# The filters' low parts move from GpSimd to VectorE in a convolution and local attention kernel

**Trace summary.** How to read it: one execution, slowest core, us unless ns; L and a number is a source line. 1 busy time by engine, 2 the same in 40 slices (tenths; PEclk the granted TensorE clock), 3 DMA queues, 4 the chain that set the end, 5 groups by cost and what they waited for, 6 DMA issues and landing times.

```text
span 881.6 us, 13971 instructions
## 1 busy us (share of the span) xinstructions
PE 811.9 (92%) x5084; PEld 768.3 (87%) x5084; DVE 648.2 (74%) x864; ACT 376.3 (43%) x647; POOL 360.1 (41%) x276
## 2 busy tenths in 40 slices
PE   4988998999999999999999999999979889996796
PEld 4987987999999998999999999999978867775685
DVE  4786898887698688769868876986466667128796
ACT  1332212344334434433443443344246688116397
POOL 3757587375267147526714752672210010005300
PEclk9999999999999999999999999999979989999999
DMA  9920414985995898689588869658299986011498
GB/s 263 372 93 1 87 37 116 218 221 136 214 198 140 234 163 219 164 186 197 141 233 164 218 158 192 155 135 240 59 241 275 263 301 273 0 50 46 164 426 365
DMA packets 249932, 162.18 MB, mean 184 GB/s; under 512 B 191833, under 2 KB 232778, under 8 KB 247178
## 3 DMA queue, kind: packets, MB, share of 16 engines
q1 hardware_dynamic: 241162, 144.52, 62.4%
q10 hardware_dynamic: 8704, 16.78, 6.4%
HBM read 99.48 MB, written 56.36 MB: 177 GB/s over the span
## 4 chain that ended last, share of the span: by engine, by line
PE 67%; DVE 13%; issue 6%; POOL 4%; DMA 4%; ACT 3%; SPq 1%; ACTq 0%; DVEq 0%; POOLq 0%
PE ps L1082 18%; PE ps L1084 18%; PE ps L1083 18%; PE ps L1152 4%; PE ps L1168 3%; PE ps L1200 3%; DVE whole L1462 2%; POOL xbuf L775 2%; DVE wsum L1435 2%; DVE wpart L1435 2%; POOL ring L764 2%; PE ps L1107 1%; DMA w1raw<-in_L_conv_w 1%; DVE logit L1542 1%; DVE y L1766 1%
## 5 line engine op out<-in xcount | busy, mean ns | idle before, releaser
L764 POOL TENSOR_TENSOR ring<-whole,ring 128x576 fp32r<-128x576 f32 x112 | 182.0, 1628 | 263.3 <-ACT ring L856 263.3
L1082 PE MATMUL ps<-w_hi,ring 128*128 128x336 f32 x832 | 276.6, 332 | 11.1 <-DVE me L1542 4.6
L1084 PE MATMUL ps<-w_hi,ring 128*128 128x336 f32 x832 | 264.1, 317 | 0.0
L1083 PE MATMUL ps<-w_lo,ring 128*128 128x336 f32 x832 | 262.8, 316 | 0.0
L1082 PEld LDWEIGHTS ps<-w_hi,ring 128*128 128x128 f32 x832 | 158.8, 191 | 12.4 <-issue 9.5
L1083 PEld LDWEIGHTS ps<-w_lo,ring 128*128 128x128 f32 x832 | 158.6, 191 | 0.0
L1084 PEld LDWEIGHTS ps<-w_hi,ring 128*128 128x128 f32 x832 | 157.5, 189 | 0.0
L856 ACT ACTIVATE ring<-whole 128x576 fp32r<-128x576 f32 x112 | 87.2, 780 | 96.1 <-POOL whole L759 51.3
L856 ACT ACTIVATE band_hi<-ps 128x320 fp32r<-128x320 f32 (+1 forms) x128 | 53.2, 419 | 134.2 <-PE ps L1152 128.1
L1082 PE MATMUL ps<-band_hi,xT_hi 128*128 128x224 f32 (+2 forms) x320 | 95.5, 298 | 9.5 <-DVE band_lo L1395 9.5
L1462 DVE SCALAR_TENSOR_TENSOR whole<-xbuf 128x576 f32<-128x576 f32 x80 | 86.1, 1078 | 12.3 <-POOL ring L764 12.3
(11 more groups left out here) (165 smaller groups left out, 1388.1 us busy)
## 6 DMA issues: line engine op xcount, KB each, us to landing
xq<-in_x SPq DMA_DIRECT2D x116, 256.0 KB, 5.1
raw<-bands SPq DMA_DIRECT2D x32, 768.0 KB, 7.2
xbuf<-in_x SPq DMA_DIRECT2D x16, 1024.0 KB, 8.7
x_dram<-x ACTq DMA_DIRECT2D x32, 512.0 KB, 4.6
x1in<-x_dram SPq DMA_DIRECT2D x7, 2048.0 KB, 13.3
bands<-wide SPq DMA_DIRECT2D x64, 199.0 KB, 5.4
out<-x1in SPq DMA_DIRECT2D x12, 1024.0 KB, 5.9
w1raw<-in_L_conv_w SPq DMA_DIRECT2D x2, 3136.0 KB, 12.7
```

Of the source, the lines that this page charges most:

```text
L764: pool.tensor_tensor(split(k, 1), positions(whole[:, k % TBUFS, :], 0, 2), split(k, 0).bitcast(F32), ALU.subtract).then_inc(sig_lo_done, 1)
L1082: pe.matmul(dst, l_hi, r_hi_, start=first, stop=False, **kw)
L1083: pe.matmul(dst, l_hi, r_lo_, start=False, stop=False, **kw)
L1084: return pe.matmul(dst, l_lo, r_hi_, start=False, stop=last, **kw)
```

**Starting point.**

| | before |
|---|---|
| timed runs, median (lowest to highest) | 887.8 us (886.98 to 891.07) |
| span of the profiled execution | 881.6 us |
| PE (TensorE matmul) busy | 811.9 us, 92% |
| DVE (VectorE) busy | 648.2 us, 74% |
| ACT (ScalarE) busy | 376.3 us, 43% |
| POOL (GpSimd) busy | 360.1 us, 41% |

**Reference program.**

```python
def layer0(x, w1, b1, w2, b2):      # x: 4 x 256 x 64 x 64
    k = conv(x, w1, pad=6, dilation=2) + b1         # 7 x 7, 256 -> 128 channels
    k = conv(k, w2) + b2                            # 1 x 1, 128 -> 49
    attn = softmax(k, axis=1)
    xp = pad(x, 6)
    shifts = stack([xp[:, :, 2*u:2*u+64, 2*v:2*v+64] for u in range(7) for v in range(7)], axis=1)
    return einsum('bkchw,bkhw->bchw', shifts, attn)

def layer1(x, ...):                 # 1 x 1 to 64, 3 x 3, 1 x 1 to 256, each with a batch norm
    h = relu(bn(conv(x, v1)))
    h = relu(bn(conv(h, v2, pad=1)))
    return relu(bn(conv(h, v3)) + x)
```

**Change tried.** The subtraction for the 20 low parts that GpSimd made is made by VectorE: behind the sum of filter i stands the low part of filter i-1, and the last of a half stands at the end. The direct low part of column 4 is made inside the sums of column 3. GpSimd's c pass of buffer 0 stands behind `slot(1)` and waits for all filter sums. The signal and the a and b passes of buffer 1 stand at column 0 of half 1 in place of column 4; ScalarE's copy for chunk 3 stands at column 2 in place of 5.

```diff
@@ -784,14 +784,6 @@
                 pool.memset(xflat(i)[:, XC - 2:XC - 2 + (SH - 1) * XC].rearrange("p (r c) -> p r c", c=XC)[:, :, 0:8], 0.0).then_inc(pads_done, 1)
                 pool.memset(xflat(i)[:, SH * XC - 2:XLEN], 0.0).then_inc(pads_done, 1)
 
-            def filter_lo(i):
-
-                cb, j = divmod(i, len(WHOLES))
-                pool.wait_ge(wsum_hi_done, i + 1)
-                w = WHOLES[j]
-                pool.tensor_tensor(w_lo[:, cb, w, :], wsum[:, i % 3, :], w_hi[:, cb, w, :].bitcast(F32), ALU.subtract
-                                   ).then_inc(wsum_lo_done, 1)
-
             def slot(k):
 
                 if 0 < k < NCHUNK - RING + 2:
@@ -809,16 +801,13 @@
             signal(2)
             sig_lo(1)
             sig_lo(2)
-            for i in range(5):
-                filter_lo(i)
-            c_of(0)
-            for i in range(5, CB * len(WHOLES)):
-                if i == 15:
-                    sig_lo(3)
-                    signal(4)
-                filter_lo(i)
+            sig_lo(3)
+            signal(4)
             for k in range(NCHUNK):
                 slot(k)
+                if k == 1:
+                    pool.wait_ge(wmade, CB * MADE[6])
+                    c_of(0)
 
             pool.wait_ge(chunk_done, NCHUNK)
             pool.wait_ge(sig_lo_done, NCHUNK)
@@ -886,7 +875,7 @@
                         whole_hi(len(WHOLES) * cb + j)
                 if (cb, v) == (0, 4):
                     sig_hi(RING - 3)
-                if (cb, v) == (1, 5):
+                if (cb, v) == (1, 2):
                     sig_hi(3)
                 if v == 6:
                     for j in range(5, 10):
@@ -1435,17 +1424,38 @@
                 dve.scalar_tensor_tensor(out=out, in0=a, scalar=factor, in1=b, op0=ALU.mult, op1=ALU.add).then_inc(wmade, 1)
                 counted[0] += 1
 
+            def direct_lo(cb, v):
+
+                w, i = DIRECT[v], K * cb + v
+                dve.wait_ge(whi_done, len(DIRECT) * cb + sorted(DIRECT).index(v) + 1)
+                dve.wait_ge(wf_done, i + 1)
+                minus(w_lo[:, cb, w, :], psW[i % 4][:, 0:NF], w_hi[:, cb, w, :].bitcast(F32)).then_inc(wlo_done, 1)
+
+            def filter_lo(i):
+
+                cb, j = divmod(i, len(WHOLES))
+                w = WHOLES[j]
+                dve.wait_ge(wsum_hi_done, i + 1)
+                minus(w_lo[:, cb, w, :], wsum[:, i % 3, :], w_hi[:, cb, w, :].bitcast(F32)).then_inc(wsum_lo_done, 1)
+
             def filters(cb, v):
 
                 dve.wait_ge(wf_done, K * cb + v + 1)
-                for kind, to, factor, a, b in SUMS[v]:
+                for n, (kind, to, factor, a, b) in enumerate(SUMS[v]):
+                    if (v, n) == (3, 5):
+                        direct_lo(cb, 4)
                     if kind == PART:
                         filter_op(wpart[:, to, :], factor, wf[:, a, :], wf[:, b, :])
                         continue
-                    i = len(WHOLES) * cb + WHOLES.index(to)
+                    j = WHOLES.index(to)
+                    i = len(WHOLES) * cb + j
                     if i >= 3:
                         dve.wait_ge(wsum_lo_done, i - 2)
                     filter_op(wsum[:, i % 3, :], factor, wf[:, 5, :] if a is None else wpart[:, a, :], wpart[:, b, :])
+                    if j:
+                        filter_lo(i - 1)
+                if v == 6:
+                    filter_lo(len(WHOLES) * cb + len(WHOLES) - 1)
 
             def signal(k):
 
@@ -1498,18 +1508,15 @@
 
             for i in range(CB * K):
                 cb, v = divmod(i, K)
-                if v in DIRECT:
-                    w = DIRECT[v]
-                    dve.wait_ge(whi_done, len(DIRECT) * cb + sorted(DIRECT).index(v) + 1)
-                    dve.wait_ge(wf_done, i + 1)
-                    minus(w_lo[:, cb, w, :], psW[i % 4][:, 0:NF], w_hi[:, cb, w, :].bitcast(F32)).then_inc(wlo_done, 1)
+                if v in (0, 3):
+                    direct_lo(cb, v)
                 if v in (3, 6):
                     filters(cb, v)
                 if (cb, v) == (0, 0):
                     signal(0)
                     a_of(0)
                     b_of(0)
-                if (cb, v) == (1, 4):
+                if (cb, v) == (1, 0):
                     signal(3)
                     a_of(1)
                     b_of(1)
```

**Forecast.** Up to 90 us the other engines hold TensorE; from there to about 580 us it is nearly always busy. Filters gain 8.0 us, the moved column pass costs 4.7 us, leaving 3.3 us: 884.5 us, range 881.0 to 888.5.

**Effect.** The edit hardly moved the run time (-0.47%).

The changed kernel takes 884.24 us (median of six runs, 880.16 to 885.31); the kernel before took 887.59 us in the same session. The ratio is 0.9953, 95% interval 0.9935 to 0.9972: faster by 0.5%. The forecast was 884.5 us.

What follows compares the result with a forecast made beforehand.

Steps and rivals of the forecast that it cites:

- The fold of the weights stalls 3.8 us: TensorE's fold of w1 with w2: the direct low part comes near 45 us and the 3.8 us stall goes.
- The last low part would come at 69 us: End of the filters: last low part ready near 69 us instead of 77.2 us, so the filters gain 8 us.
- the forecast's own prices: VectorE's filters: 25 operations of about 0.53 us and some 1 us of ScalarE waits per half of the channels.
- The column pass moved behind the filters: GpSimd: buffer 0's 4.7 us pass, formerly hidden among filters, now stands between chunk 4's and chunk 5's work.
- the chain to chunk 6: From the last low part to chunk 6: starts at 69.2 us instead of 77.2 us, but is 4.7 us longer.
- Chunk 6 would start 3.3 us earlier: Start of chunk 6 on TensorE: 8.0 - 4.7 = 3.3 us gained, a little more if the freed start is cleaner.
- TensorE would idle about 5 us ahead of chunk 6: TensorE ahead of chunk 6: about 5 us idle, first matmuls maybe at the lower clock, costing perhaps 1 us.
- A start gained here would be kept: From 90 us to about 580 us TensorE is nearly always busy, so an earlier start should be kept.
- The way to a slower kernel: VectorE's ScalarE waits hold its filters to 77 us as before; the added column pass makes it about 892.5 us.
- the sign: Whole kernel: faster by over 0.5% 0.36, within 0.5% 0.56, slower by over 0.5% 0.08.

**Why the prediction came out right, though two of its steps were off.**

The main cause of the gain is that VectorE makes the 20 filter low parts itself. With this part alone (the column pass beside the filters and buffer 1's passes at their old places) the kernel took 883.3 us against 889.4 us, ratio 0.9933, while the whole change has 0.9953. The last low part ended at 71.8 us in place of 77.2 us, and chunk 6 started at 85.5 us in place of 90.7 us. The other parts do not bring it alone: with buffer 1's passes alone moved up the ratio was 0.9985, and with the column pass alone moved behind the filters it was 1.0035, slower.

| low parts on VectorE | column pass behind filters | buffer 1's passes up | last low part | chunk 6 | ratio |
|---|---|---|---|---|---|
| no | no | no | 77.24 | 90.72 | 1 |
| yes | no | no | 71.81 | 85.51 | 0.9933 |
| no | yes | no | 74.08 | 91.40 | 1.0035 |
| no | no | yes | 77.31 | 90.81 | 0.9985 |
| yes | yes | no | 70.24 | 87.76 | 0.9994 |
| yes | no | yes | 70.80 | 84.50 | 0.9930 |
| yes | yes | yes (the change) | 67.38 | 84.94 | 0.9953 |

The intervals reach about 0.002 to either side. The second and the fourth row were timed on another chip than the third, fifth and sixth, and the last row in an earlier session, each beside the kernel before. The low parts left on GpSimd with both other parts made was not measured. So the order of 0.9930, 0.9933 and 0.9953 is likely and not proved. In the sixth row the pass stood behind the signal of chunk 4, not at its place of before.

Step by step, what the forecast said:

- The fold of the weights stalls 3.8 us for a late direct low part, and this goes. It held: that low part came at 44.35 us (45 was said), and the fold ended without a wait. The passes of buffer 1 ended at 51.4 us (51 was said).
- The last low part would come at 69 us, a gain of 8.0 us. It came at 67.38 us, a gain of 9.86 us. This step was mis-sized, and its working does not give its result: 25 operations of 0.53 us and 1 us of waits are 14.3 us, which from 51 us gives 65.3 us and not 69 us. In the trace VectorE made 31 operations from 51.31 us to the last low part, 29 for the filters and two direct low parts, in 16.07 us; with 31 the forecast's own prices give 68.4 us. Those prices were too high. In the code every filter operation waits for the end of the filter operation ahead of it, which gives them a spacing of 0.54 to 0.61 us. A low part has no such wait: put between two of them it starts 0.43 us behind the sum, and the next filter operation starts 0.42 us behind it, and the idle time on ScalarE there was 0.47 us. The column 6 filters of the second half, 14 operations, took 60.61 to 67.38 us = 6.77 us; before, with GpSimd in the loop, 68.16 to 77.24 us = 9.08 us; with the low parts alone moved to VectorE 64.30 to 71.81 us = 7.51 us, where a GpSimd operation still stretched one sum to 1.27 us.
- The column pass moved behind the filters makes the chain to chunk 6 4.7 us longer. It held nearly: from the last low part to chunk 6 it was 90.72 - 77.24 = 13.48 us before and 84.94 - 67.38 = 17.56 us after, 4.08 us more.
- Chunk 6 would start 3.3 us earlier, or a little more. It started 9.86 - 4.08 = 5.78 us earlier.
- TensorE would idle about 5 us ahead of chunk 6, at a cost of perhaps 1 us by the lower clock, which the forecast named but did not take off its sum. The idle time was 4.80 us. The cost was under-sized: 5.78 us of lead had become 3.30 us at 99 us, at the combination group (the first three `logit` combinations that VectorE runs in a row, waiting for TensorE), and the window from 80 to 100 us had a granted clock of 0.83 where the kernel before had 0.99. With 30 extra matmuls in that idle time the clock stayed at 1.00, the group came at 96.4 us instead of 98.8 us, and the kernel took 880.9 us, ratio 0.9927.
- A start gained here would be kept. In the two traces a further 1.3 us of lead was gone at 185 us, at VectorE's first y addition for the projection, with clocks of 0.91 and 0.83 between 120 and 160 us against 1.00 and 0.91 before. This does not hang on the lead: with buffer 1's passes alone moved up, chunk 6 started as late as before, the clocks were 0.91 and 0.83 too, and the way from the group to the first y addition took 86.8 us, where it was 86.6 us in the changed kernel and 85.3 us before. In the traces of the other five kernels it was 84.6 to 84.7 us with clocks of 0.91 and 1.00 and 85.5 us with 0.91 twice. From 185 us (1.98 us) to 625 us (1.91 us) the lead held. Behind 680 us it turned into a lag of 1.9 us in this one pair of executions, with a clock of 0.83 against 1.00 in one window; this stretch took between 82.9 and 87.4 us in the traces of all eight kernels, and whether the change has a part in that stays open.
- The way to a slower kernel, that VectorE's waits for ScalarE hold the filters at 77 us and the time becomes 892.5 us, did not happen: those waits were 0.47 us within the filters and 0.24 us ahead of the direct low part.

The forecast gain of 3.3 us met the measured 3.35 us because two errors cancelled: the start of chunk 6 gained 2.5 us more than forecast, and the clock, which was not in the sum, took 2.5 us back by 99 us. So the close fit of the number is luck, while the sign and the chain to chunk 6 were read rightly.

That GpSimd slows VectorE is shown by one sum of the kernel before: it took 2.23 us beside the column pass, and 0.51 us at the same place when the pass alone was moved away. With the pass put beside the filters of the second half in the changed kernel, the last low part moved from 67.38 to 70.80 us, 3.4 us for a pass of 4.70 us. The Trainium skill, page "SBUF — State Buffer", section "SBUF: two separate sides", states that a VectorE operation with two SBUF inputs and a GpSimd operation that reads SBUF share one pair of ports, which whoever starts first holds for the whole instruction. The trace agrees: a pass is two operations of about 2.35 us (4.70 us for both), and a sum that began 0.52 us behind the first of them took 2.23 us and so ended 0.40 us behind it.

Behind the 4.80 us wait the first matmul took 0.62 us and the next ones began every 0.28 us; later, at a granted clock of 1.00, they began every 0.15 us. The Trainium skill, page "TensorE: Matmul & The Clock Gate", section "Part 1: The HAM clock gate (the "warmup" mystery)", states that a gate sets the clock to 1.2 or 2.4 GHz by how busy the engine has recently been. The records agree with the two levels.

**What to carry to other kernels.**

When work moves between two engines, price it by its place in the chain: a subtraction placed between two operations that wait for each other took 0.42 us of VectorE, and the hand-over it replaced had cost more (7.51 us in place of 9.08 us for five filters). When a change gathers TensorE's short waits into one long one, read the granted clock behind it: one wait of 4.80 us cost 2.5 us beyond itself, and harmless matmuls in the gap bought that back. The length of a wait alone does not tell: two waits of 2.10 and 2.13 us cost nothing in one kernel, and waits of 1.04 and 2.15 us cost 1.5 us in another. And a single profile can point the other way from the times (883.0 against 881.6 us here), so settle the sign by timed runs and use the traces for the stages.

**What was not expected of the hardware.**

- Thirty matmuls whose result nobody reads, 4.76 us of TensorE time, made the combination group come 2.4 us earlier; the timed ratio went from 0.9953 to 0.9927, with intervals that still overlap.
- The last low part came 3.4 us later with the column pass beside the filters, yet chunk 6 started 0.4 us earlier and the combination group 2.9 us earlier. Behind waits of 2.10 and 2.13 us the clock stayed at 1.00 there, and behind one of 4.80 us it was 0.83. Short waits are no safety, though: behind waits of 1.04 and 2.15 us, in the kernel with the low parts alone moved, it was 0.91. Nor does the cost follow the length of the wait: from the start of chunk 6 to the combination group it was 13.1 us behind a wait of 5.19 us, 13.9 us behind 4.80 us, 12.7 us behind 4.46 us, and 11.4 us where the clock stayed up.
- The same kernel ran between 880.16 us at a mean clock of 0.984 and 885.31 us at 0.972: a spread larger than the gain of the change.
